# A graph network's pair and attention layers: TensorE's new rows first, and VectorE's attention sum, spread and leak ahead of its maximum

**Trace summary.** The page is one execution under the profiler, slowest core; times in us unless marked ns, Lnnn a source line. Parts: engine busy times, 40 slices in busy tenths (PEclk is TensorE's granted clock), DMA queues, the critical chain, the costliest instruction groups (busy, mean ns, idle before and its releaser), DMA issues. The chain is left out here.

```text
span 5553.7 us, 56951 instructions
## 1 busy us (share of the span) xinstructions
PE 3403.8 (61%) x12150; PEld 2006.5 (36%) x12150; DVE 3720.3 (67%) x4303; ACT 1752.0 (32%) x3305; POOL 3543.8 (64%) x3662
## 2 busy tenths in 40 slices
PE   3556668784555555555555543777777777777771
PEld 2334445433333332333333322344444444444440
DVE  9988987753333333333333343888888888888886
ACT  1233334463111111111111111444444444444441
POOL 5440004246777777777777767777777777777773
PEclk8566657886777777777777765877778787777775
DMA  8675648743444444444444422444444444444431
GB/s 198 213 192 198 204 136 248 234 34 94 118 119 119 119 119 119 114 119 118 119 119 119 119 68 60 100 104 104 101 104 105 104 104 103 104 104 104 104 91 31
DMA packets 994791, 677.97 MB, mean 122 GB/s; under 512 B 645273, under 2 KB 798667, under 8 KB 993734
## 3 DMA queue, kind: packets, MB, share of 16 engines
q1 hardware_dynamic: 718424, 341.42, 25.0%
q0 software_dynamic: 116880, 124.33, 11.9%
q10 hardware_dynamic: 159390, 211.24, 10.9%
HBM read 344.06 MB, written 332.55 MB: 122 GB/s over the span
## 5 line engine op out<-in xcount | busy, mean ns | idle before, releaser
L1461 POOL DMA_INDIRECT got<-tabg,ix x1568 | 1481.7, 945 | 487.3 <-issue 477.4
L1655 POOL DMA_INDIRECT got<-tabg,ix x1568 | 1481.9, 945 | 477.6 <-issue 477.6
L175 PE MATMUL p_got<-ident,got 128*128 128x128 f32 (+1 forms) x784 | 209.5, 420 | 912.9 <-DMA got<-tabg,ix 912.9
L1575 DVE TENSOR_TENSOR pre<-own,p_got 128x512 f32<-128x512 f32 x196 | 134.4, 686 | 883.3 <-PE p_got L175 834.7
L182 PE MATMUL p_out<-ident,run 128*128 128x128 f32 (+1 forms) x3136 | 652.9, 355 | 73.8 <-DVE run L498 54.9
L182 PEld LDWEIGHTS p_out<-ident,run 128*128 128x128 f32 (+1 forms) x3136 | 547.6, 216 | 401.6 <-issue 325.0
L1528 ACT ACTIVATE hid<-pre,B 128x512 f32<-128x512 f32 x196 | 141.2, 720 | 1278.6 <-DVE pre L1575 1278.6
L175 PEld LDWEIGHTS p_got<-ident,got 128*128 128x128 f32 (+1 forms) x784 | 134.4, 209 | 961.2 <-DMA got<-tabg,ix 961.2
L168 PE MATMUL p_got<-ident,got 128*128 128x128 f32 (+1 forms) x784 | 178.0, 368 | 491.1 <-DMA got<-tabg,ix 490.5
L1559 DVE TENSOR_TENSOR_SCAN own<-mk,own,p_first 128x512 f32<-128x512 bf16 x195 | 248.6, 1275 | 295.0 <-PE p_first L175 295.0
L613 ACT ACTIVATE rows<-p_out 128x512 f32<-128x512 f32 x392 | 228.1, 597 | 513.5 <-PE p_out L182 489.6
(11 more groups left out here) (348 smaller groups left out, 6963.9 us busy)
## 6 DMA issues: line engine op xcount, KB each, us to landing
t<-rows ACTq DMA_DIRECT2D x195, 512.0 KB
first<-start SPq DMA_DIRECT2D x390, 256.0 KB
t<-rows ACTq DMA_DIRECT2D x195, 288.0 KB
got<-tabg,ix POOLq DMA_INDIRECT x3136
start<-zeros SPq DMA_DIRECT2D x100, 500.0 KB
ea<-in_ea_dram SPq DMA_DIRECT2D x390, 128.0 KB
mk<-marks SPq DMA_DIRECT2D x780, 64.0 KB, 2.7
start<-zeros SPq DMA_DIRECT2D x195, 256.0 KB
```

Of the source, the lines that this page charges most:

```text
L175: mm = nc.tensor.transpose(by_place(bank, g)[:, :, cc], by_edges[0:g.p, cc, :, :].rearrange("p h f -> p (h f)"), ident[0:g.p, 0:g.p])
L1461: nc.gpsimd.indirect_dma_start(got[s][0:g.p, cc, h, :], None, tabg, bass.IndirectOffsetOnAxis(ap=ix[0:g.p, g.n, h, cc:cc + 1], axis=0)).th ...
L1655: nc.gpsimd.indirect_dma_start(got[s][0:g.p, cc, h, :], None, tabg, bass.IndirectOffsetOnAxis(ap=ix[0:g.p, g.n, h, cc:cc + 1], axis=0)).th ...
```

**Old kernel.**

| | before |
|---|---|
| median of three runs | 5558.59 us |
| the profiled execution | 5555.45 us, span 5553.7 us |
| PE, PEld, DVE, ACT, POOL busy over the span | 61%, 36%, 67%, 32%, 64% |
| pair layer's gathers (L1461) | first starts at 1328.7, last at 3286.9 us; 1481.7 us busy, 487.3 us idle before them |
| pair layer's products L1481, L1483 | 1035 and 933 ns each, two of each a group |
| attention layer's gathers (L1655) | first starts at 3449.1, last at 5407.5 us |
| 4500 to 5000 us: PE, PEld, DVE, ACT, POOL busy | 379.4, 209.3, 441.5, 212.2, 378.1 us; granted TensorE clock 0.77 of full |
| 2500 to 3000 us: the same | 270.0, 159.2, 195.8, 97.3, 378.1 us; clock 0.72 |

**Reference program.**

```python
# pair layer (L2)
h = relu(concat([x[src], x[dst]]) @ W1 + b1)
interaction = h @ W2 + b2
gated = interaction * sigmoid(interaction @ Wg + bg)
summed = segment_sum(gated, src)
...
# attention layer (L3): 4 heads of 16 features
g = leaky_relu(xl[src] + xr[dst] + edge_attr @ W_e, 0.2)
logits = einsum('ehc,hc->eh', g, att)
amax = segment_max(logits, dst)
ex = exp(logits - amax[dst])
denom = segment_sum(ex, dst)
alpha = ex / (denom[dst] + 1e-16)
out = segment_sum(xl[src] * alpha, dst) + bias
```

**Modification.** In the pair layer TensorE's list begins with the newest rows and the gathered rows. In the attention layer VectorE does `attend`, `spread` and `leak` first, together, and then the maximum, the exponents and the accumulation of the older group; ScalarE does `fifths` ahead of `exps`; TensorE's product that spreads the resets is a step of its own, after `first_rows`.

```diff
@@ edges_3, TensorE
-                each(pe, (3, interact), (5, turn_back), (0, first_rows), (1, gathered_rows))
+                each(pe, (0, first_rows), (1, gathered_rows), (3, interact), (5, turn_back))
@@ edges_4, TensorE, the end of score(g)
                     nc.tensor.matmul(p_logit[g.slot(2)][:, 0:g.w], AT[:, :], act_in[g.slot(2)][:, 0:g.w], start=True, stop=True).then_inc(scored, 1)
+
+                def reset(g):
                     wait_from(pe, falls, g.n)
                     nc.tensor.matmul(p_reset[:, 0:g.w], sel2[:, :], rs[g.slot(AHEAD)][:, 0:g.w], start=True, stop=True).then_inc(resets, 1)
 
-                each_group(pe, (2, score), (1, add_edge_terms), (0, first_rows), (3, turn_back), (3, small_back), (0, gathered_rows), (0, edge_rows))
+                each_group(pe, (2, score), (1, add_edge_terms), (0, first_rows), (2, reset), (3, turn_back), (3, small_back), (0, gathered_rows), (0, edge_rows))
@@ edges_4, ScalarE
-                each_group(act, (2, exps), (1, fifths), (3, to_rows), (3, store), (0, their_rows), (0, edge_rows), (1, keep_logits))
+                each_group(act, (1, fifths), (2, exps), (3, to_rows), (3, store), (0, their_rows), (0, edge_rows), (1, keep_logits))
@@ edges_4, VectorE
-                each_group(dve, (2, maximum), (2, exponents), (1, attend), (0, spread), (1, leak), (2, accumulate))
+                each_group(dve, (1, attend), (0, spread), (1, leak), (2, maximum), (2, exponents), (2, accumulate))
```

**Forecast.** It took a closed attention-layer ring of 11.7 us a group, against the gathers' 10.0, as the bound: 1.7 us on 195 groups, about 335 us, plus 4 us in the pair layer; 5558.6 + 339 = 5898 us, range 5800 to 6020.

**Effect.** Change in run time: +12.8%.

The changed kernel takes 6266.84 us (median of eight runs, 6263.11 to 6277.38) against 5558.01 us for the kernel before, measured alternately with it: a ratio of 1.128, with a 95% interval of 1.1268 to 1.1292, or 709 us more. The forecast was 5898 us with a range of 5800 to 6020: the direction was right, the size half of what came.

The account below looks back on a forecast made before the run.

Parts of the forecast that it names:

- GpSimd sets the pace, so the change can't gain: Both layers: GpSimd's gathers, 10.0 us a group, wait for no other engine, so nothing shortened brings the end forward.
- The pair layer keeps its pace: Pair layer: TensorE does the same work, interaction products one group later; every ring stays far under 10 us.
- the 4 us expected behind its last gather: Pair layer: some 4 us of TensorE's later interaction products remain behind the last gather and add to the time.
- A ring closes through the shared bank: Attention layer: TensorE's edge-row turn waits for ScalarE's copy out of p_small; 11.7 us against 10.0, about 335 us over 195 groups.
- VectorE's and ScalarE's part: Attention layer: sum, spread and leak 2.36 us, maximum and exponents 3.26, then 1.3 to the end of the sums' copy.
- the first term: Attention layer, VectorE: attention sum, spread and leak take 2.36 us, read from 4507.80 to 4510.16.
- TensorE's part: Attention layer: turn of edge rows to end of edge terms, 4.98 us less some 0.2 for the reset product: 4.8 us.
- 11.7 us: Attention layer: predicted length of the closed ring of waits per group, against 10.0 us for the gathers.

**Why the direction was right and the size wrong.**

The change makes the kernel 12.8% slower, and the cause is a ring of waits in the attention layer that is longer than GpSimd's gathers. `p_small` is one bank that holds in turn the turned edge rows of a new group and the weight sums of an old one. ScalarE works its list in order, and its copy of the old sums out of `p_small` stands behind both exponentials of the group in work. These need VectorE's exponents. With the attention sum, the spread and the leak moved ahead of the exponents, the exponents come after the newest group's attention sum; the attention sum needs TensorE's edge terms; these follow the turn of the edge rows; and that turn needs `p_small` free, which is that copy. One round took 13.62 us in place of 10.0, and 3.62 x 195 groups = 706 us of the 709 lost. With the exponentials put behind the copies in ScalarE's list, and nothing else altered, the kernel took 5566.5 us against 5559.7 for the kernel before.

- **GpSimd sets the pace, so the change can't gain: right.** Its gathers waited for no other engine before, and shortening anything else had nothing to give.
- **The pair layer keeps its pace: right.** With its new order alone the kernel took 5560.5 us, ratio 0.9998 (0.9988 to 1.0009). Of the 4 us expected behind its last gather the traces show some 3 (165.0 to 165.8 us in place of 162.2 to the next layer's first gather).
- **A ring closes through the shared bank: right.** The changed trace has 857.3 us of TensorE waiting for ScalarE's copy of the sums and 715.6 us of GpSimd waiting for a turn. With only the copies of the sums moved ahead of the exponentials the kernel took 5676.5 us: that wait was gone, and the rest of the ring, the copy of the edge rows behind the exponentials, kept 10.57 us a group.
- **VectorE's and ScalarE's part, from the attention sum to the end of the copy, 2.36 + 3.26 + 1.3 = 6.92 us: nearly right.** It measured 7.25 us as a mean to the turn that follows: 2.56 for attention sum, spread and leak, 3.33 for maximum and exponents, 1.26 to the end of the copy, and 0.11 from there to the turn, which the sum left out. The 0.20 in the first term lies between the attention sum and the spread (0.78 us from start to start in place of 0.59). The spread's waits for the newest rows' turn, 3.5 us over 96 rounds, are too short to explain it; the cause stays open.
- **TensorE's part, from the turn of the edge rows to the end of the edge terms, 4.8 us: the step that failed.** With the 0.11 us from there to the attention sum it measured 6.40 us as a mean, 5.11 to 6.87. Two things were missed. The 4.8 came from a single group of the kernel before, 4.98 us less 0.2 for the reset product; over the groups from 4000 to 5300 us the same stretch took 5.33 us as a mean, 3.79 to 7.24. That is 0.35 us. And the products' time was carried over as if the clock did not depend on where the engine waits, which is the other 1.1 us or so; a run shows 0.76 of them. The ring puts nearly 5 us of TensorE's idle time straight ahead of them: their means went from 742 to 878 ns up to 1027 to 1091 ns, and the granted clock from 0.78 to 0.73 of full. With two products of filler in that idle time the clock was 0.80, the stretch took 5.64 us in place of 6.40, and the kernel took 6099.2 us, 168 us less, though TensorE did more.

So 11.7 us became 13.65: 0.33 more on VectorE and ScalarE, 1.6 more on TensorE. With 195 groups that is some 375 us, about the distance between 5898 and 6267. The range was too narrow: it allowed some half a microsecond a group either way, while TensorE's stretch had taken anything from 3.79 to 7.24 us in the kernel before.

The Trainium skill (TensorE: Matmul & The Clock Gate, Part 1: The HAM clock gate) says that the array runs at 1.2 GHz after it has been idle and at 2.4 GHz once it has been busy, so that waits between bursts of matmuls bring the lower clock back. The traces here agree: in the rounds read from 4500 us before and from 4805 us after, the granted clock is 0.50 in the first work behind the idle time and 1.00 later, and filling the idle time brought the mean from 0.73 to 0.80.

**What to carry to other kernels.**

When the order of one engine's list changes, follow for every shared buffer who must empty it and what stands ahead of that emptying in the same engine's list; the price of a closed ring is its full sum less the old pace, each round. Take the lengths of the ring's TensorE steps from the stage's means and from its slowest groups, not from one group, and expect them to lie nearer the lower clock if the ring has TensorE wait just ahead of them. If a reordering closes such a ring, moving the copies that free buffers ahead of the step with the late input may open it again, as it did here to within 0.2% of the time before.

**What the runs showed of the hardware that was not expected.**

More work on TensorE made the kernel faster: about 1.95 us of filler a group (four instructions of 609 ns, which overlap) cut the wall time of a group from 13.65 to 12.86 us, since it lies in idle time and raises the granted clock of what follows. And a lower clock moves with the idle time: the turns of the gathered rows, slow in the kernel before (367 ns), were fast in the changed one (281 ns) without any edit of them, while the products took their place. With only the copies of the old sums moved ahead of the exponentials, TensorE waits ahead of the edge terms, and the logit product ahead of that wait took 606 ns in place of 1027.
